# Attention's router logits with weights stationary and 512 tokens moving, then transposed; VectorE's router work for two groups spread over eight steps

## The diff under test

It touches the three groups that are routed inside attention, and nothing else. First, their logits. `pe_logits_by_expert` keeps the router weights stationary (16 columns, then 8) and moves the 512 tokens of the group: four matmuls, whose result has experts on partitions 0 to 15 and fills the 512 columns of `psJ`. ACT copies it to a new tile `lgT` of 16 x 512 (`act_logits`), and PE transposes that in four pieces back to the place where DVE looks for it (`pe_logits_turned`). The transpositions and `take` stand at the head of the step behind that of `LOGITS` (table `TAKES`). Second, DVE's chain: `slots` is cut in three (`positions`, `places`, `totals`), and for groups 0 and 1 the pieces stand in (n, 4) `take` and `compare`, then `choose` (n+1, 0), `take_counts` (n+1, 1), `positions` (n+1, 2), `places` (n+1, 3), `totals` (n+1, 4), `difference` (n+2, 0), `payload` (n+2, 1), `shares` (n+2, 2), with n = 9 and 13. For group 2 `compare` and `choose` stay together, and everything from `take_counts` to `payload` stands in (16, 3). Third, the scatters of POOL move with the later `shares`: group 1 has one left in period 15, five in 16 and two in 17.

```diff
+def pe_logits_by_expert(pe, m, xTh, xTl, g, dst):
+    cols = slice(g * CH, (g + 1) * CH)
+    for k in range(KD):
+        pe.matmul(dst[0:2 * NE], m.wr[:, k].rearrange("p a e -> p (a e)"), xTh[:, k, cols],
+                  start=k == 0, stop=True, skip_group_check=True)
+        mm = pe.matmul(dst[0:NE], m.wr[:, k, 0], xTl[:, k, cols], start=False, stop=True, skip_group_check=True)
+    mm.then_inc(m.lgT_ready, 1)
+
+
+def pe_logits_turned(pe, m, lgT, g, ident, dst):
+    pe.wait_ge(m.lgT_done, g + 1)
+    for i in range(TPC):
+        mm = pe.transpose(dst[:, i * 2 * NE:(i + 1) * 2 * NE], lgT[:, i * P:(i + 1) * P], ident[0:2 * NE, 0:2 * NE])
+    mm.then_inc(m.lg_ready, 1)
+
+
+def act_logits(act, m, lgT, g, src):
+    act.wait_ge(m.lgT_ready, g + 1)
+    act.activation(lgT[:], src[0:2 * NE], ACT.Copy).then_inc(m.lgT_done, 1)
...
         LOGITS = {(9, 3): 0, (13, 3): 1, (16, 1): 2}
+        TAKES = {(9, 4): 0, (13, 4): 1, (16, 2): 2}
         RANKS = {(10, 1): 0, (14, 1): 1, (16, 3): 2}
-        RATIOS = {(10, 4): 0, (14, 4): 1, (17, 0): 2}
-        SEND = {0: [(n, u) for n in (11, 12, 13, 14) for u in (0, 3)],
-                1: [(n, u) for n in (15, 16) for u in (0, 2, 3, 4)],
-                2: [(n, u) for n in (17, 18) for u in range(1, NSTEP)]}
+        RATIOS = {(11, 2): 0, (15, 2): 1, (17, 0): 2}
+        SEND = {0: [(11, 4)] + [(n, u) for n in (12, 13, 14) for u in (0, 3)] + [(14, 4)],
+                1: [(15, 4)] + [(16, u) for u in range(NSTEP)] + [(17, 0), (17, 1)],
+                2: [(17, u) for u in range(2, NSTEP)] + [(18, u) for u in range(NSTEP)]}
...
+                        if (n, u) in TAKES:
+                            pe_logits_turned(pe, m, lgT, TAKES[n, u], ident, psJ[:, 2 * P:4 * P])
...
-                            pe_logits(pe, m, xTh, xTl, g, psJ[:, 2 * P:4 * P])
+                            pe_logits_by_expert(pe, m, xTh, xTl, g, psJ)
...
+                        if (n, u) in LOGITS:
+                            act_logits(act, m, lgT, LOGITS[n, u], psJ)
...
+                        if (n, u) in TAKES:
+                            group = Routing(dve, m, 1, TAKES[n, u])
+                            group.take(psJ[:, 2 * P:4 * P])
...
-                        if (n, u) in LOGITS:
-                            group = Routing(dve, m, 1, LOGITS[n, u])
-                            group.take(psJ[:, 2 * P:4 * P])
-                        if (n, u - 1) in LOGITS:
+                        if (n, u) in TAKES:
                             group.compare()
+                            if n == 16:
+                                group.choose()
+                        if (n, u) in ((10, 0), (14, 0)):
                             group.choose()
                         if (n, u) in RANKS:
                             group.take_counts(psJ[:, 3 * P:4 * P])
-                        if (n, u - 1) in RANKS:
-                            group.slots()
+                            if n == 16:
+                                group.positions()
+                                group.places()
+                                group.totals()
+                                group.difference()
+                                group.payload(xn)
+                        if (n, u) in ((10, 2), (14, 2)):
+                            group.positions()
+                        if (n, u) in ((10, 3), (14, 3)):
+                            group.places()
+                        if (n, u) in ((10, 4), (14, 4)):
+                            group.totals()
+                        if (n, u) in ((11, 0), (15, 0)):
                             group.difference()
+                        if (n, u) in ((11, 1), (15, 1)):
                             group.payload(xn)
```

More of the change, by code:

```diff
@@ L866, in __init__ @@
         self.lg_ready, self.pre_ready = sem("f_lg"), sem("f_pre")
+        self.lgT_ready, self.lgT_done = sem("f_lgT"), sem("f_lgT_done")
         self.route, self.th_done = sem("f_route"), sem("f_th_done")
@@ L1022, in slots, with by_i, positions @@
     def slots(self):
-        dve, m = self.dve, self.m
-        by_i = lambda a: a.rearrange("p (e i) -> p e i", e=NE)
+        self.positions()
+        self.places()
+        self.totals()
+    @staticmethod
+    def by_i(a):
+        return a.rearrange("p (e i) -> p e i", e=NE)
+    def positions(self):
+        dve, m, by_i = self.dve, self.m, self.by_i
         self.step(dve.tensor_tensor_scan(m.cum[:], m.ones8[:], m.tot[:], 0.0, ALU.mult, ALU.add))
@@ L1029, in slots, with places @@
         self.step(dve.tensor_tensor(m.slot[:], m.slot[:], m.adj[:].unsqueeze(2).broadcast_to([P, NE, TPC]), ALU.add))
+    def places(self):
+        dve, m = self.dve, self.m
         self.step(dve.tensor_tensor(m.prod[:], m.pick[:], m.slot[:].unsqueeze(1).broadcast_to([P, 2, NE, TPC]), ALU.mult))
@@ L1032, in slots, with totals @@
         self.step(dve.tensor_copy(m.slots[:, self.g], m.slotf[:]))
+    def totals(self):
+        dve, m, by_i = self.dve, self.m, self.by_i
         self.step(dve.tensor_reduce(m.got[:], by_i(m.tot[:]), AX.X, ALU.add))
@@ L1856, in periods @@
         OT = sb("OT", [P, NQUAD * P])
+        lgT = sb("lgT", [2 * NE, CH])
         prob = sb("prob", [P, 2, 2, 2 * 2 * P])
```

## What the kernel has to compute

```python
x = x + attn_a(layernorm(x), ...)                # a gated recurrence, 6 heads
x = x + ffn(layernorm(x), ...)
x = x + attn_b(layernorm(x), Wq, Wkv, Wk, Wv, Wo)  # 16 heads of 16, window of 128
x = x + ffn(layernorm(x), ...)
# ffn, for each of 2048 tokens of 256 values:
logits = h @ router_w.T                          # 8 experts
vals, idx = lax.top_k(softmax(logits), 2)        # two experts a token
vals = vals / vals.sum(axis=-1, keepdims=True)
y = (silu(gate) * up) @ down_proj[e].T           # for each chosen expert e
```

## Baseline

| | us |
|---|---|
| median of 3 runs | 842.26 |
| lowest, highest | 841.49, 844.06 |
| time of the profiled execution | 838.02 |
| its span, first to last instruction | 836.2 |
| PE, DVE, ACT, POOL busy in the span | 656.8, 512.0, 292.0, 313.4 |
| mean granted clock of PE, as a share of full | 0.809 |

### One profiled run, no edit

The page is one execution under the profiler, slowest core; times in us unless marked ns, Lnnn a source line. Parts: engine busy times, 40 slices in busy tenths (PEclk is TensorE's granted clock), DMA queues, the critical chain, the costliest instruction groups (busy, mean ns, idle before and its releaser), DMA issues. The chain is left out here.

```text
span 836.2 us, 14360 instructions
## 1 busy us (share of the span) xinstructions
PE 656.8 (79%) x4603; PEld 511.3 (61%) x4603; DVE 512.0 (61%) x1353; ACT 292.0 (35%) x534; POOL 313.4 (37%) x360
## 2 busy tenths in 40 slices
PE   1785798796545999963569999997997877999970
PEld 1664676585533677743357877786885655677750
DVE  5585497988883744457444667775677474644433
ACT  1341415233101444443303455442542331344430
POOL 0101111132262377767101334332643672363345
PEclk9978798897565999995555899985987765899995
DMA  8799100004021363325552255325150811243329
GB/s 251 238 351 352 52 2 0 1 8 141 1 76 60 98 190 108 94 78 189 77 76 47 32 78 78 53 28 84 32 88 15 227 76 61 86 151 104 105 71 301
DMA packets 68204, 86.92 MB, mean 104 GB/s; under 512 B 8789, under 2 KB 62690, under 8 KB 67268
## 3 DMA queue, kind: packets, MB, share of 16 engines
q1 hardware_dynamic: 61316, 67.81, 32.8%
q0 software_dynamic: 6816, 18.19, 5.9%
HBM read 35.14 MB, written 39.06 MB: 89 GB/s over the span
## 5 line engine op out<-in xcount | busy, mean ns | idle before, releaser
L1238 POOL DMA_INDIRECT back<-f_yout,f_target x78 | 76.8, 985 | 110.7 <-ACT f_yout L1376 76.6
L1293 PE MATMUL bank<-f_wgu,f_xt 128*128 x312 | 112.4, 484 | 3.3 <-ACT f_xt L1361 3.3
L1438 DVE TENSOR_TENSOR f_hid<-f_act_g,bank 128x176 f32<-128x176 f32 x78 | 26.4, 338 | 96.8 <-ACT f_act_g L1368 93.3
L1315 PE MATMUL bank<-f_wd,f_hT 88*128 x312 | 80.3, 381 | 0.0
L2142 ACT ACTIVATE b_prob<-bank 128x1024 f32<-128x1024 f32 x60 | 61.4, 1023 | 54.0 <-PE bank L1984 53.7
L1910 POOL TENSOR_SCALAR_AFFINE_SELECT b_prob<-b_prob 128x512 f32<-128x512 f32 x60 | 38.0, 634 | 111.1 <-ACT b_prob L2142 110.9
L1122 POOL DMA_INDIRECT xs<-xn,f_slots x64 | 64.7, 1011 | 34.0 <-DVE xn L1055 14.9
L1293 PEld LDWEIGHTS bank<-f_wgu,f_xt 128*128 128x128 f32 x312 | 58.5, 197 | 30.7 <-issue 9.0
L2199 DVE COPY_PREDICATED bank<-b_later,bank 128x512 f32<-128x512 int32 x60 | 41.5, 692 | 30.5 <-PE bank L1955 26.8
L1315 PEld LDWEIGHTS bank<-f_wd,f_hT 88*128 88x128 f32 x312 | 53.4, 191 | 4.6
L1912 POOL TENSOR_SCALAR_AFFINE_SELECT b_prob<-b_prob 128x512 f32<-128x512 f32 x64 | 41.9, 655 | 35.8 <-ACT b_prob L2139 35.8
(11 more groups left out here) (321 smaller groups left out, 1661.4 us busy)
## 6 DMA issues: line engine op xcount, KB each, us to landing
xs<-f_zero SPq DMA_DIRECT2D x8, 2176.0 KB, 19.8
f_xin<-xs SPq DMA_DIRECT2D x78, 136.0 KB, 2.1
f_wgu<-in_wgu SPq DMA_DIRECT2D x4, 1408.0 KB, 14.2
f_wgu<-back SPq DMA_DIRECT2D x8, 512.0 KB, 4.5
b_QS<-b_qh SPq DMA_DIRECT2D x32, 128.0 KB
b_KS<-b_kh SPq DMA_DIRECT2D x32, 128.0 KB, 5.6
f_back<-back SPq DMA_DIRECT2D x8, 512.0 KB, 7.4
f_wd<-in_wd SPq DMA_DIRECT2D x4, 968.0 KB
```

Of the source, the lines that this page charges most:

```text
L1238: pool.indirect_dma_start(m.back, bass.IndirectOffsetOnAxis(target[:, g % AR:g % AR + 1], 0), yout[:, g % YB], None, bounds_check=2 * 2 * ...
L1293: mm = pe.matmul(psG[:, g % 2, 0:2 * FH], xt[:, g % 2, k * P:(k + 1) * P], m.gu[:, k, bass.ds(e, 2 * FH)], start=k == 0, stop=k == KD - 1)
L1315: mm = pe.matmul(psY[:, g % 2, 0:D], hT[:, g % 2, k * P:(k + 1) * P], m.wd[:, k, bass.ds(e, D)], start=k == 0, stop=k == 1)
```

## Timing with the edit

Run time went down by 1.1%.

| | before | changed |
|---|---|---|
| median of the runs, us | 841.88 (4 runs) | 829.80 (4 runs) |
| lowest, highest, us | 836.74, 844.06 | 827.07, 838.60 |
| ratio, 95% interval | | 0.9886 [0.9843, 0.9929] |
| profiled execution's time, its span, us | 838.02, 836.2 | 838.60, 836.9 |

The changed kernel is 1.1% faster; 826.3 us had been forecast, with 821 to 837 as the range. The profiled execution is the slowest of its four, as long as the one profiled of before: its totals show no gain, and only a division by period shows what the change did.

What follows compares the result with a forecast made beforehand. Plain periods were taken as bound by PE, router periods as lengthened by logits, DVE's work between maxima and low clock. Gains 9.1 + 6.2 + 1.2 - 0.5 = 16.0 us from 842.26 gave 826.3 us, range 821 to 837.

Steps and rivals of the forecast that it cites:

- The bound: Plain periods bound by PE; router cost from PE's logits, DVE's work between two maxima, and the lower clock behind both.
- The sizes of groups 0 and 1: Router cost in n = 9 to 11: 6.0 us for 15.1; in n = 13 to 15: 5.7 for 11.9.
- The logits: Group 0's logits in the new form: 2.3 us against 1.87, a loss of 0.45 us.
- the clock mostly stays: Behind the new logits in period 9 PE's clock mostly holds; 2.8 us a group hang on it.
- 9.1 + 6.2 = 15.3: Gains in us forecast for group 0 (9.1) and group 1 (6.2).
- the long gap of period 10: PE's 4.53 us wait for q's low part, taken as cause of period 10's clock fall, which should not come.
- the fall behind the logits: Clock falling to half inside the persistent scores behind the logits, priced at 2.8 us for each of groups 0 and 1.
- The row itself: Before the change, behind group 0's narrow logits: clock falls to 1.2 GHz at 549.92, back at about 557.
- The rival with the clock: Groups 0 and 1: the clock falls behind the logits all the same; 831.9 us, chance 0.25 for 829 to 832.
- POOL's 1.2 us: Period 15: three scatters leave, PE's 1.30 us wait for the mask goes; 1.2 us less.
- Group 2's 0.5 us: Group 2: logits lose 0.45 us and some 4 us of DVE's work moves earlier; together 0.5 us more.
- 16.0 us forecast: Whole kernel: total gain of 9.1 + 6.2 + 1.2 - 0.5 us, taken from the median 842.26.

Runs made afterwards that it cites:

- after_again: The changed kernel's same code run again, in the first group: 829.84 us (821.31 to 832.94), ratio 0.9878 to the kernel before.
- after_third: The changed kernel's same code run a third time, in the third group: 829.92 us (823.05 to 841.65), ratio 0.9918 to the kernel before.
- spread_only: DVE's pieces and POOL's scatter table as changed, logits and take as in the kernel before: 829.88 us, ratio 0.9893.
- logits_only: Only the logits and take as changed, DVE's other work and POOL's scatters as in the kernel before: 839.98 us, ratio 1.0026.
- sends_only: The kernel before with only the changed table of POOL's scatters: 841.71 us, ratio 1.001.
- slots_whole: The changed kernel with positions, places and totals together again in (10, 2) and (14, 2): 833.04 us, ratio 0.9951 to the kernel before.
- loads_later: The changed kernel with the experts' weights issued behind block 15's maximum rows, measured twice: 825.20 us, ratio 0.9867, and 827.75 us, 0.9922, to the kernel before.
- turned_later: The changed kernel with the logits' transpositions behind the step's transposed scores: 829.71 us, ratio 0.9896 to the kernel before.
- both_later: The changed kernel with the logits' transpositions behind the transposed scores and the experts' weights behind block 15's rows: 826.36 us, ratio 0.9886 to the kernel before.
- before_loads_later: The kernel before with the experts' weights issued behind block 15's maximum rows: 839.03 us, ratio 0.9973.
- choose_early: The changed kernel with choose back in (9, 4) and (13, 4), behind compare: 833.97 us, ratio 0.9945 to the kernel before.

## Afterwards

### Why the forecast was near, step by step

Lengths of the stretches in us, from one profile each:

| | n = 4-8 | n = 9-11 | n = 13-14 | n = 15 to group 3's logits |
|---|---|---|---|---|
| before | 67.6 | 53.0 | 35.3 | 61.2 |
| changed | 76.5 | 49.5 | 32.1 | 63.1 |
| after_again | 71.8 | 47.2 | 32.1 | 62.9 |
| after_third | 67.7 | 46.0 | 33.4 | 60.6 |
| the forecast | as before | 43.9 | 29.1 | 60.5 |

And the router's periods one by one:

| | n = 9 | 10 | 11 | 13 | 14 |
|---|---|---|---|---|---|
| the forecast | 14.0 | 17.3 | 12.6 | 14.0 | 15.1 |
| changed | 18.38 | 15.83 | 15.33 | 18.21 | 13.91 |
| after_again | 14.90 | 17.05 | 15.30 | 18.18 | 13.95 |
| after_third | 14.89 | 16.01 | 15.14 | 14.91 | 18.44 |

The bound was read rightly: DVE's work between two maxima. spread_only has all of the gain, logits_only and sends_only none that can be told, and slots_whole puts a part of the idle time back, us for us.

The sizes of groups 0 and 1 are right in sum where the clock is up. The shortest of each period over the profiles (14.89 of loads_later, 15.72 of turned_later at a clock of 0.92, 12.52 of spread_only) give 43.1 us for 43.9, and loads_later's n = 13 and 14 give 28.6 for 29.1. The logits took 2.12 for 2.3. That the sums agree is partly luck, since two errors cancel in each. Period 10 at 15.7 to 16.0 us beat the 17.3 forecast and period 9 at 14.9 missed 14.0; n = 14 at 13.7 beat 15.1 and n = 13 at 14.9 missed 14.0. More of the work between the logits and the next maxima shows in the first period of a group (`compare`, by its place; no run tests it), and less of it in the second.

The term that was mis-sized is the clock: "I take it that the clock mostly stays". The three profiles of the changed code take 49.5, 47.2 and 46.0 us for n = 9 to 11 and 32.1, 32.1 and 33.4 for n = 13 and 14, so groups 0 and 1 give back 6.7, 9.0 and 9.0 us together (88.3 less the two sums), where 9.1 + 6.2 = 15.3 had been forecast. Over more profiles it is somewhat better: the four with DVE's old order have 89.4 us on average for the two groups, the five with the changed router (these three and both of loads_later) 79.3, so 10.1 us less.

Two things were wrong in that term. First, the long gap of period 10 was not the only thing that brings the clock down; it falls without one at the end of even periods as well. At the end of period 10 it does so in nine of the ten profiles with DVE's work spread (not in spread_only). In seven of them it comes 2 to 3 us behind the 0.9 to 1.1 us that PE still idles there, in both_later and slots_whole inside that idle time. So n = 11 takes 15.1 to 15.3 us in the three profiles for the 12.6 forecast. Whether that short gap brings it is not shown.

Second, the fall behind the logits was priced at 2.8 us a group, and it does not show where it was looked for: n = 9 and 13 take 14.9 us with it (clock 0.86 to 0.90) and without (1.00), since DVE sets the pace there. What reaches into the next period can cost: n = 10 took 17.05 us in after_again for 16.01 in after_third, and n = 14, with a second fall behind the first, 18.44 for 13.9. The row itself was read rightly. In the profiles with the narrow matmuls (before, before_loads_later, sends_only, spread_only) the clock falls in all eight places, 3.0 to 3.3 us behind the first of them. With the new form it falls within 5 us in six of twenty: group 0 of logits_only, after_again and both_later, group 1 of after_third, both of choose_early. So the new form makes this fall rarer, but logits_only shows no gain from it. The rival with the clock had the right ingredient, but tied it to the logits alone, and in the changed kernel's first profile the clock falls 13.5 us ahead of them. The Trainium skill (TensorE: Matmul & The Clock Gate, Part 4: PE-mode transpose) says that transpositions don't count as work of PE for its clock. As the forecast read it, this would bring the fall each time; the fourteen places without it speak against that reading, at least for four such small ones.

POOL's 1.2 us were right as a wait and wrong as a gain: sends_only takes the wait away and gives 1.001. Group 2's 0.5 us was measured by no run. Against 16.0 us forecast the medians give 12.1, 13.2 and 10.3 us, and the ratios 9.6, 10.3 and 6.9. The profiles cannot close this account to better than a few us, and part of the nearness of 829.8 to 826.3 is luck in that sense. Stretches that the change doesn't touch differ too: (1, 0) starts between 426.35 and 433.05 us, and the time behind group 3's logits is 127.4 to 131.9 us over the profiles. And the four profiles with DVE's old order have n = 4 to 8 in 67.6 to 68.5 us, while of the ten with its work spread four have 76 us, two 72 and four 67.5 to 67.7. The 68.5 is sends_only, where the clock falls at the end of period 8 too and n = 9 takes 19.15 us, so the kernel before is not free of it. Whether the change makes the fall in plain periods likelier, or these are too few, stays open.

The Trainium skill (TensorE: Matmul & The Clock Gate, Back-to-back issue gap) gives 131 ns as the sustained spacing at 512 columns. The logits' rows are 0.24 and 0.23 us apart, so the measurement decides against it here; they are nearer to the 216 ns that the same section's formula gives for a matmul by itself at full clock. The page on DMA (the Trainium skill, DMA: Bandwidth & Descriptors, Queues, rings and completion order) says that each DMA engine takes its ring's descriptors in order. The table of the 4 KB rows behind 4.75 MB agrees: 23.1 to 23.9 us after the weights in each of the four.

### What to carry to other kernels

When two engines go in lockstep, add up the small instructions of the slower one between two of its hand-overs, not in the whole period: where all of its slack was used up, their time came out of PE one for one here (1.80 us for 1.81, 3.64 for 3.60), and the same instructions one step further on cost less. A term that says the clock will hold should be priced with profiles of several executions of the same code, since one shows a single choice. And a wait that an edit takes away is worth only what comes behind it leaves: the 1.30 us of POOL and the 3.2 us of the transfer were both removed, each alone, without a gain that could be told.

### What was not expected of the hardware

The granted clock falls for 10 to 11 us in plain periods with PE over 90% busy, and whether it does differs from one execution of the same code to the next: n = 5 takes 15.36, 15.14 and 11.85 us, n = 9 18.38, 14.90 and 14.89. Each fall costs a plain odd period 3.2 to 3.5 us (15.36 - 11.85, 14.92 - 11.70), and executions of the changed kernel lie 11 to 19 us apart (823.05 to 841.65 in after_third). How much of that is the clock's was not measured. What starts a fall was not found: the transfers beside it are the same in executions with and without. The work ahead of it seems to matter all the same: behind the sixteen matmuls of 16 or 8 columns it came in eight places of eight, behind the four of 512 columns with their transpositions in six of twenty.
